# Four instructions change places in one software-pipelined attention step

## The chip, the cores and the metric

The kernel runs on one core of one Trainium2 chip, in a single launch. The metric is the device time of that launch in microseconds (us). A core has five engines with queues of their own, which run in order and meet only at semaphores: TensorE (PE; its weight loads are listed apart as PEld), VectorE (DVE), ScalarE (ACT), GpSimd (POOL) and SyncE (SP), which here only issues transfers.

## The reference, cut to what matters

A batch of 16 sequences of 128 tokens and 128 features goes through two layers. Each is a residual pair of an attention and a feed-forward part. The change touches only the first attention, which is itself two attentions in a row:

```
# side attention (one head): the side input is key and value
q    = x + emb[stage]
p    = softmax(q @ side.T)
y    = p @ side
# causal attention with 16 heads of width 8
q, k = rope(y @ Wq.T), rope(y @ Wk.T);  v = y @ Wv.T
a    = softmax(causal(q @ k.T / sqrt(8))) @ v
x    = x + a @ Wo.T
```

After it come a gated feed-forward network with a mixture of 8 experts, and the second layer. Everything is float32 but a few operands that are split into bf16 parts.

## The kernel before, in words

Of the span, the first attention takes roughly the first 145 us. Its 16 sequences go through a software pipeline that is written out by hand: each engine has a loop over the step t, and in one step it works on several sequences at different depths. In step t TensorE works on

- c = t: the side attention's weighted sum of c+1 (its transposed probabilities `pts` from the previous transposition, then the product with `vs`, L431), the projections to q, k and v of sequence c (L400, L404), and the side scores of c+2 (L445);
- h = t-1: the scores of 16 heads, in four groups of 4 heads that stand in four row groups of the array (`scores`, L337). They serve only to find the row maxima, on VectorE (`maxima`, L780);
- e = t-2: the transposition of those maxima (`turn_maxima`, L377), which ScalarE spreads by head into `nmbd` (`spread_maxima`, L645);
- m = t-3: the scores again, transposed (`turned`, L342), on top of the bounds from `nmbd` (`bounds`, L348); ScalarE takes their exponentials into `pth` (`exps`, L638) and GpSimd zeroes what lies above the diagonal (`below`, L272);
- o = t-4: the values weighed by `pth` (`values`, L362 to 365) and the sums of `pth` (`sums`, L359); both are 16 products of 32 columns in four column groups (L354), in two parts of bank 7;
- u = t-5: the output projection (`result`, L371), after VectorE has divided values by sums (`weighed`: a reciprocal of 128x128, L786, and a product into `aot`, L789). VectorE then adds the result to x (`added`, L793).

The order on an engine is the order of the code, and nothing else sorts it. Four hand-overs between engines matter below:

- bank 0 holds, one after another, the side scores, the transposed probabilities `pn`, and the side output y. ScalarE copies the second to `pts` (L680) and the third to `yts` (L683). The side scores of the next sequence (L445) wait for the copy `yts`, since they overwrite the bank.
- L431 waits for `pts`, which stands in ScalarE's queue behind two exponentials.
- the second half of `scores` (groups 2 and 3) waits until VectorE has read groups 0 and 1 out of the same two banks: eight `maxima` instructions.
- `bounds` of the second half waits for all four copies of `nmbd`.

In the first steps (up to t = 3) `turn_over` adds products of zeros to fill TensorE (L330). After the loop over t TensorE finishes the last sequences in a hand-written tail (L537 to 572), mixed with the first products of the feed-forward network.

Of the kernel before, what the change touches and what calls it, by code (L numbers as in the profile page):

```python
# [11 lines left out]
ACT = mybir.ActivationFunctionType  # L12
AX = mybir.AxisListType.X

P = 128
# [58 lines left out]
def layer0(nc, D, on, mask_loads):  # L74
# [101 lines left out]
    def is_in(b):  # L176
        return 0 <= b < B
# [148 lines left out]
    def _(pe):  # L326
# [52 lines left out]
        for t in range(-2, B + 1):  # L379
# [41 lines left out]
                pe.transpose(bank[0][:, 0:P], pn[:, (c + 1) % 2, :], ident[:, :]).then_inc(a_ptp, 1)  # L421
            if t == B:
                break
            if is_in(o):
                values(o)
            if is_in(c + 1):
                if c <= 3:
                    turn_over(1)
                ge(pe, a_pt, c + 2)
                ge(pe, s_vs[(c + 1) % 2], 16 * ((c + 1) // 2 + 1))  # L430
                pe.matmul(bank[0][:, 0:P], vs[:, (c + 1) % 2, :], pts[:, (c + 1) % 2, :], start=True, stop=True).then_inc(a_ytp, 1)  # L431
                if c <= 3:
                    turn_over(3)
            if is_in(u):
                result(u)
            if is_in(e):
                turn_maxima(e)
            if is_in(o):
                sums(o)
            if is_in(c + 2):  # L440
                if c + 2 == FIRST:
                    pe.wait_ge(s_in[1], 32)
# [92 lines left out]

        load.wait(pe, "gated")
        turn_maxima(B - 2)  # L537
        values(B - 4)
        result(B - 5)
        sums(B - 4)  # L540
        turn_maxima(B - 1)
        bounds(B - 2, 2)
# [79 lines left out]
    def _(act):  # L622
# [26 lines left out]
        for t in range(-1, B + 1):  # L649
# [27 lines left out]
            if is_in(c + 1):  # L677
                ge(act, a_ptp, c + 2)
                ge(act, a_ytp, c)
                act.activation(pts[:, q, :], bank[0][:, 0:P], ACT.Copy).then_inc(a_pt, 1)  # L680
                ge(act, a_ytp, c + 2)
                ge(act, a_vp, c)
                act.activation(yts[:, q, :], bank[0][:, 0:P], ACT.Copy).then_inc(a_yt, 1)  # L683
            if t == 0:
                act.wait_ge(s_ident, 16)
                act.activation(identb[:, :], ident[:, :], ACT.Copy).then_inc(a_bits, 1)
                act.wait_ge(s_own, 16)
            if is_in(e):
                spread_maxima(e)


        def gelu(t, w):
# [71 lines left out]
    def _(dve):  # L764
# [30 lines left out]
        for t in range(-1, B + 1):  # L795
            c, h, u = t, t - 1, t - 5
            if is_in(c + 1):
                q = (c + 1) % 2
                ge(dve, a_s, c + 2)
                ge(dve, a_exp, c)  # L800
                dve.tensor_reduce(nmc[:, q:q + 1], bank[0][:, 0:P], AX, ALU.max, negate=True).then_inc(a_max, 1)  # L801
            if is_in(u):
                weighed(u)
            if t == 1:
                dve.wait_ge(s_causal, 16)
            if is_in(h):
                maxima(h, 0)
                maxima(h, 1)
            if is_in(c + 1):
                ge(dve, a_exp, c + 2)  # L810
                ge(dve, a_pn, c)
                dve.reciprocal(rc[:, q:q + 1], sumc[:, q:q + 1]).then_inc(a_rec, 1)
            if is_in(c):
                if c == 0:
                    dve.wait_ge(s_rope0, 16)
                ge(dve, a_qk, c + 1)
                ge(dve, a_rope, c)
                dve.tensor_tensor(rtmp[:, :, :], bank[2].rearrange("p (j s) -> p j s", j=4), rope0[:, :, :],
                                  ALU.mult).then_inc(a_rt, 1)
                ge(dve, a_rt, c + 1)  # L820
                ge(dve, a_st, 4 * (c - 3))
                ge(dve, a_qbd, c - 3)
                dve.tensor_tensor(qkr[:, c % 4, :, :], rtmp[:, 0:4:2, :], rtmp[:, 1:4:2, :], ALU.add).then_inc(a_rope, 1)  # L823
            if is_in(h):
                maxima(h, 2)
                maxima(h, 3)
            if is_in(u):
                added(u)

        def hidden(t, w):  # L830
            ge(dve, b_gel[w], t + 1)
# [118 lines left out]
                dve.tensor_tensor(sc[:, t % 2, 4 * j:4 * j + 4, :], c2t[:, t:t + 1, :].to_broadcast([P, 4, P]),  # L950
                                  spread(t)[j].rearrange("p (e s) -> p e s", e=4), ALU.mult).then_inc(c_sc, 1)

        weighed(B - 4)
        added(B - 4)
        weighed(B - 3)
        load.wait(dve, "mixture")
# [669 lines left out]
```

## Time and profile before

| | |
|---|---|
| time, median of 3 runs | 421.11 us (420.61 to 421.41) |
| the profiled execution: time | 420.97 us |
| the profiled execution: span from first to last instruction | 419.2 us |
| mean granted TensorE clock | 0.977 of full speed |
| busy share of the span: PE, DVE, ACT, POOL | 92%, 57%, 43%, 35% |
| first start of the head scores (L337), last start | 20.1 us, 140.6 us |
| pace of a step from t = 5 on (two neighbouring starts of L445) | 7.98 us (81.72 and 89.69) |

PE's busy share is the modelled length of pipelined products, so it says little about spare time. What matters is which wait ends last within a step. The rows below are from the timeline view: start, length from the first start to the last end, engine, line, operation, tiles, count, and in brackets the idle time before it with what ended it. Two neighbouring rows of an engine may overlap, since an instruction starts while the one before it drains.

### The profile page before, as it was taken

To read this page: it belongs to the slowest core of one execution; us is meant where nothing else is said; L and a number is where in the kernel's file an instruction comes from. 1 tells how busy PE (TensorE), PEld (TensorE's weight loads), DVE (VectorE), ACT (ScalarE), POOL (GpSimd) and SP (SyncE) were. 2 spreads that over 40 slices of the span, in tenths; PEclk is the share of its full clock that TensorE was granted. 3 is DMA by queue.
4 is the path that set the end of the run, shared out by engine and by line. 5 is a ranking of instruction groups with operands and counts; after the bars stand their busy time and mean duration, and the time that the engine had idled before them with its cause. 6 is when DMAs were issued, how large, how long until landed. Compare 5 with 4: busy or idle time off the path is not lost.

```text
span 419.2 us, 10883 instructions
## 1 busy us (share of the span) xinstructions
PE 387.3 (92%) x3699; PEld 298.7 (71%) x3699; DVE 240.5 (57%) x1045; ACT 181.5 (43%) x565; POOL 146.0 (35%) x347
## 2 busy tenths in 40 slices
PE   5988899999999898999999999899799999999796
PEld 2544556555555488999999978777567777777685
DVE  3176687787788653222225537875346777776445
ACT  1325666666665642222352532101245555554354
POOL 1247778777767540000020141030023333333310
PEclk8699999999999999999999999999889999999999
DMA  8220000000185112444434400000000000000002
GB/s 269 72 106 12 10 8 9 15 9 8 22 278 179 39 41 75 152 152 139 137 107 149 151 2 2 0 2 2 0 2 0 3 2 1 3 2 0 2 25 77
DMA packets 18743, 23.69 MB, mean 57 GB/s; under 512 B 3042, under 2 KB 10370, under 8 KB 18690
## 3 DMA queue, kind: packets, MB, share of 16 engines
q1 hardware_dynamic: 17538, 21.83, 16.3%
q10 hardware_dynamic: 1152, 1.18, 0.9%
q8 instruction: 30, 0.49, 0.5%
q14 instruction: 23, 0.19, 0.2%
HBM read 21.96 MB, written 1.05 MB: 55 GB/s over the span
## 4 chain that ended last, share of the span: by engine, by line
PE 58%; issue 16%; DVE 12%; POOL 7%; ACT 5%; DMA 1%; POOLq 1%; SPq 0%; DVEq 0%; ACTq 0%
PE ps L458 14%; PE ps L465 7%; PE ps L527 6%; PE ps L337 6%; DVE nsh L780 5%; PE ps L354 4%; POOL rs L1111 3%; PE ps L1171 3%; DVE rdn L786 2%; POOL qk L1104 2%; PE ps L431 2%; ACT pth L638 2%; PE ps L512 2%; PE ps L330 2%; PE ps L445 1%
## 5 line engine op out<-in xcount | busy, mean ns | idle before, releaser
L780 DVE CUSTOM_DVE_ANT_0 nsh<-causal,ps 128x128 f32<-128x128 f32 x256 | 55.8, 283 | 8.5 <-PE ps L337 7.1
L833 DVE TENSOR_TENSOR hid<-gel,ps 128x512 f32<-128x512 f32 x32 | 22.0, 687 | 58.0 <-ACT gel L695 58.0
L695 ACT ACTIVATE gel<-ps 128x512 f32<-128x512 f32 x32 | 19.1, 597 | 61.4 <-PE ps L458 61.4
L638 ACT ACTIVATE pth<-ps 128x512 f32<-128x512 f32 x64 | 34.5, 596 | 23.0 <-PE ps L342 22.9
L272 POOL TENSOR_SCALAR_AFFINE_SELECT pth<-pth 128x512 f32<-128x512 f32 x64 | 39.3, 640 | 10.6 <-ACT pth L638 9.8
L337 PE MATMUL ps<-kbd,qkr 32*128 32x512 f32 x128 | 36.1, 636 | 5.9 <-DVE nmh L780 5.9
L1104 POOL TENSOR_TENSOR qk<-rtm 128x256 f32<-128x256 f32 x16 | 11.6, 727 | 73.3 <-DVE rtm L1410 73.3
L458 PE MATMUL ps<-xx,swi 128*128 128x128 f32 x256 | 31.7, 277 | 1.5 <-DVE hid L833 1.5
L527 PE MATMUL ps<-we,sc 128*128 128x128 f32 x256 | 32.8, 281 | 0.0
L458 PE MATMUL ps<-xx,ewi 128*128 128x128 f32 x256 | 31.8, 277 | 0.8 <-issue 0.8
L258 POOL TENSOR_SCALAR kbd<-qkr,own 128x128 f32<-128x128 f32 x64 | 22.7, 374 | 28.3 <-DVE qkr L823 28.3
L342 PE MATMUL ps<-qbd,qkr 32*128 32x512 f32 x128 | 32.3, 612 | 0.0
L458 PEld LDWEIGHTS ps<-xx,ewi 128*128 128x128 f32 x256 | 29.8, 192 | 2.4 <-issue 2.3
L527 PEld LDWEIGHTS ps<-we,sc 128*128 128x128 f32 x256 | 29.8, 191 | 2.4 <-issue 1.1
L458 PEld LDWEIGHTS ps<-xx,swi 128*128 128x128 f32 x256 | 29.9, 192 | 1.9 <-issue 1.9
L310 POOL TENSOR_SCALAR est<-est,wgt 128x128 f32<-128x128 f32 x12 | 4.2, 375 | 74.2 <-DVE wgt L858 74.2
L400 PEld LDWEIGHTS ps<-yts,wqk 128*128 128x128 f32 x128 | 16.3, 200 | 11.4 <-issue 11.4
L950 DVE TENSOR_TENSOR sc<-c2t,ps 128x512 f32<-128x512 f32 x32 | 20.5, 682 | 5.1 <-PE ps L512 3.6
L264 POOL TENSOR_SCALAR qbd<-qkr,own 128x128 f32<-128x128 f32 x64 | 22.7, 380 | 0.0
L780 DVE DVE_READ_ACCUMULATOR2_ANT nmh<- 128x1 f32 x256 | 21.2, 83 | 0.0
L316 POOL TENSOR_SCALAR gbd<-gst,own 128x128 bf16<-128x128 bf16 x24 | 8.4, 377 | 35.9 <-ACT gst L717 35.9
L801 DVE TENSOR_REDUCE nmc<-ps 128x1 f32<-128x128 f32 x16 | 4.7, 291 | 27.2 <-PE ps L445 27.2
(187 smaller groups left out, 882.4 us busy)
## 6 DMA issues: line engine op xcount, KB each, us to landing
ewi<-in_ewi SPq DMA_DIRECT2D x32, 256.0 KB, 2.8
ewo<-in_ewo SPq DMA_DIRECT2D x16, 256.0 KB, 3.4
mk<-in_masks SPq DMA_DIRECT2D x16, 64.5 KB, 1.8
vs<-in_v SPq DMA_DIRECT2D x16, 64.0 KB, 1.8
out_dram<-fin SPq DMA_DIRECT2D x8, 128.0 KB, 1.8
xx<-in_xt SPq DMA_DIRECT2D x1, 768.0 KB, 8.3
kt<-in_kt SPq DMA_DIRECT2D x1, 768.0 KB, 9.8
wsub<-in_wsub SPq DMA_DIRECT2D x1, 516.0 KB, 3.8
```

The costliest lines, as they stand in the source:

```text
L258: ins = pool.tensor_scalar(kbd[:, c % 2, j, :], qkr[:, c % 4, 1, :], own[:, 0, j:j + 1], 1.0, ALU.mult, ALU.mult)
L264: ins = pool.tensor_scalar(qbd[:, c % 4, j, :], qkr[:, c % 4, 0, :], own[:, 0, j:j + 1], 1.0, ALU.mult, ALU.mult)
L272: pool.affine_select(part, part, pattern=[[0, HQ], [1, P]], compare_op=ALU.is_ge, fill=0.0, base=0, channel_multiplier=-1).then_inc(a_se, 1)
L337: pe.matmul(bank[3 + g % 2], qkr[32 * g:32 * g + 32, h % 4, 0, :], kbd[32 * g:32 * g + 32, h % 2, :, :], start=True, stop=True).then_inc(a ...
L342: pe.matmul(turned_bank(m, g), qkr[32 * g:32 * g + 32, m % 4, 1, :], qbd[32 * g:32 * g + 32, m % 4, :, :], start=False, stop=True).then_in ...
L458: ins = pe.matmul(room[2 * w + j][:, c * P:(c + 1) * P], wi[:, j, c * P:(c + 1) * P], xx[:, 1, t, :], start=True, stop=True)
L465: ins = pe.matmul(room[4 + t % 2][:, w * P:(w + 1) * P], w_out[:, c, :], hid[:, t % 2, w, c * P:(c + 1) * P], start=(c == 0), stop=(c == F ...
L527: ins = pe.matmul(to, sc[:, t % 2, e, :], load["we"][:, e * P:(e + 1) * P], start=False, stop=(e == NE - 1))
L638: act.activation(pth[:, m % 2, HQ * g:HQ * (g + 1), :], turned_bank(m, g).rearrange("p (j q) -> p j q", j=HQ), ACT.Exp, scale=-1.0).then_i ...
L780: ins = dve.tensor_tensor_reduce(nsh[:, g % 2, j, :], causal[:, :], bank[3 + g % 2][:, j * P:(j + 1) * P], 1.0, -3 * NEG, ALU.add, ALU.min ...
L833: dve.tensor_tensor(hid[:, t % 2, w, :], gel[:, w, :], room[2 * w + 1], ALU.mult).then_inc(b_hid[w], 1)
L950: dve.tensor_tensor(sc[:, t % 2, 4 * j:4 * j + 4, :], c2t[:, t:t + 1, :].to_broadcast([P, 4, P]), spread(t)[j].rearrange("p (e s) -> p e s ...
```

## The change

Nothing is added or removed; instructions keep their operands and their semaphores and change places in three queues.

- PE, in each step: `turn_maxima(e)`, `result(u)`, `values(o)` and `sums(o)` now stand together, in that order, behind the transposition of `pn`; the product with `vs` comes after them, and the next side scores right behind it. Before, `values` stood ahead of that product and `result`, `turn_maxima` and `sums` between it and the side scores.
- ACT, in each step: `spread_maxima(e)` comes between the copies `pts` and `yts`; before, it came behind `yts`.
- DVE, in each step: `weighed` comes at the end of the step that makes its sums, behind `added`; before, it came in the next step, between the reduction for the side softmax (`nmc`, L801) and the head maxima.
- In the tail, `result(B - 5)` goes ahead of `values(B - 4)`, and VectorE's `weighed(B - 4)` is now part of the loop.

```diff
@@ TensorE, step t
             if is_in(o):
                 values(o)
+                sums(o)
...
-            if is_in(u):
-                result(u)
-            if is_in(e):
-                turn_maxima(e)
-            if is_in(o):
-                sums(o)
@@ TensorE, step t, ahead of values(o)
+            if is_in(e):
+                turn_maxima(e)
+            if is_in(u):
+                result(u)
@@ ScalarE, step t
                 act.activation(pts[:, q, :], bank[0][:, 0:P], ACT.Copy).then_inc(a_pt, 1)
-                ge(act, a_ytp, c + 2)
-                ge(act, a_vp, c)
-                act.activation(yts[:, q, :], bank[0][:, 0:P], ACT.Copy).then_inc(a_yt, 1)
...
             if is_in(e):
                 spread_maxima(e)
+            if is_in(c + 1):
+                ge(act, a_ytp, c + 2)
+                ge(act, a_vp, c)
+                act.activation(yts[:, q, :], bank[0][:, 0:P], ACT.Copy).then_inc(a_yt, 1)
@@ VectorE, step t
-            if is_in(u):
-                weighed(u)
...
             if is_in(u):
                 added(u)
+            if is_in(u + 1):
+                weighed(u + 1)
```

On TensorE, in a step of the steady part, from the transposition of `pn` to the next side scores; `pth,vz` are the values, `pth,heads` the sums, `pts,vs` the side output, `aot,wo` the result, `identb,mx` the maxima, `kt,qts` the side scores. Before:

```order
L421 MATMUL ps<-ident,pn 128x128 [waits a_pn]
L354 MATMUL ps<-pth,vz 32x128 [waits a_aot,a_v,a_se]
L354 MATMUL ps<-pth,vz 32x128 x15
L431 MATMUL ps<-pts,vs 128x128 [waits s_vs1,a_pt]
L371 MATMUL ps<-aot,wo 128x128 [waits a_x,a_v,a_aot]
L377 MATMUL ps<-identb,mx 128x128 [waits a_rt,a_nb,a_lo]
L354 MATMUL ps<-pth,heads 32x128 x16
L445 MATMUL ps<-kt,qts 128x128 [waits a_yt,a_qt]
```

And now, on TensorE at the same place (the lines moved by a few, L431 is L436 and L445 is L444):

```order
L421 MATMUL ps<-ident,pn 128x128 [waits a_pn]
L377 MATMUL ps<-identb,mx 128x128 [waits a_rt,a_nb,a_lo]
L371 MATMUL ps<-aot,wo 128x128 [waits a_x,a_v,a_aot]
L354 MATMUL ps<-pth,vz 32x128 [waits a_aot,a_v,a_se]
L354 MATMUL ps<-pth,vz 32x128 x15
L354 MATMUL ps<-pth,heads 32x128 x16
L436 MATMUL ps<-pts,vs 128x128 [waits s_vs1,a_pt]
L444 MATMUL ps<-kt,qts 128x128 [waits a_yt,a_qt]
```

The three pieces that stood between the side output and the next side scores moved ahead of the side output, so that these two now stand next to each other.

On ScalarE, in a step of the steady part, from the second pair of exponentials to the next step's side exponential; before:

```order
L638 ACTIVATE pth<-ps 128x512 [waits a_st] x2
L680 ACTIVATE pts<-ps 128x128 [waits a_ytp,a_ptp]
L683 ACTIVATE yts<-ps 128x128 [waits a_vp,a_ytp]
L645 ACTIVATE nmbd<-ps,own 128x128 [waits a_st,a_mt]
L645 ACTIVATE nmbd<-ps,own 128x128 x3
L654 ACTIVATE pc,sumc<-ps,nmc 128x128 [waits a_max]
```

And now, on ScalarE at the same place:

```order
L637 ACTIVATE pth<-ps 128x512 [waits a_st] x2
L679 ACTIVATE pts<-ps 128x128 [waits a_ytp,a_ptp]
L644 ACTIVATE nmbd<-ps,own 128x128 [waits a_st,a_mt]
L644 ACTIVATE nmbd<-ps,own 128x128 x3
L689 ACTIVATE yts<-ps 128x128 [waits a_vp,a_ytp]
L653 ACTIVATE pc,sumc<-ps,nmc 128x128 [waits a_max]
```

The four copies of `nmbd` moved ahead of `yts`.

On VectorE, at the border of two steps (the next step's head maxima follow); before:

```order
L793 TENSOR_TENSOR xx<-ps,xx 128x128 [waits a_ow]
L801 TENSOR_REDUCE nmc<-ps 128x1 [waits a_exp,a_s]
L786 RECIPROCAL rdn<-ps 128x128 [waits a_dn]
L789 TENSOR_TENSOR aot<-ps,rdn 128x128 [waits a_ow,a_rd]
L780 ISA nsh,nmh<-causal,ps 128x128 [waits a_lo,a_hm,a_hs]
```

And now, on VectorE at the same place:

```order
L793 TENSOR_TENSOR xx<-ps,xx 128x128 [waits a_ow]
L786 RECIPROCAL rdn<-ps 128x128 [waits a_dn]
L789 TENSOR_TENSOR aot<-ps,rdn 128x128 [waits a_ow,a_rd]
L801 TENSOR_REDUCE nmc<-ps 128x1 [waits a_exp,a_s]
L780 ISA nsh,nmh<-causal,ps 128x128 [waits a_lo,a_hm,a_hs]
```

The reciprocal and the product behind it moved ahead of `nmc`, from between `nmc` and the head maxima.

## Rows read from the trace of the kernel before

**Rows 1.** The profile's page, granted TensorE clock in 40 slices of 10.5 us, tenths.

```profile
PEclk8699999999999999999999999999889999999999
```

**Rows 2.** Timeline of PE, one steady step, t = 9: start, length, line, tiles.

```profile
81.72 0.49 PE L445 MATMUL ps<-kt,qts 128*128 128x128 f32 x2
82.14 0.39 PE L348 MATMUL ps<-nmbd,minus 32*128 32x512 bf16 x2
...
82.73 0.62 PE L337 MATMUL ps<-kbd,qkr 32*128 32x512 f32 x2
...
85.44 0.70 PE L337 MATMUL ps<-kbd,qkr 32*128 32x512 f32 x2 [0.42 <-DVE nmh L780]
...
86.77 1.08 PE L354 MATMUL ps<-pth,vz 128*32 128x128 f32 x32
87.99 0.49 PE L431 MATMUL ps<-pts,vs 128*128 128x128 f32 x2
88.31 0.39 PE L371 MATMUL ps<-aot,wo 128*128 128x128 f32 x2
...
88.68 1.08 PE L354 MATMUL ps<-pth,heads 128*32 128x128 f32 x32
89.69 0.49 PE L445 MATMUL ps<-kt,qts 128*128 128x128 f32 x2
```

**Rows 3.** Timeline of ACT, the same step.

```profile
87.65 0.28 ACT L680 ACTIVATE pts<-ps 128x128 f32<-128x128 f32 x1
88.51 0.28 ACT L683 ACTIVATE yts<-ps 128x128 f32<-128x128 f32 x1 [0.58 <-PE ps L431]
88.79 1.14 ACT L645 ACTIVATE nmbd<-ps,own 128x128 bf16<-128x128 bf16 x4
```

**Rows 4.** Timeline of DVE, the beginning of that step.

```profile
82.24 0.29 DVE L801 TENSOR_REDUCE nmc<-ps 128x1 f32<-128x128 f32 x1 [1.19 <-PE ps L445]
82.45 0.94 DVE L786 RECIPROCAL rdn<-ps 128x128 f32<-128x128 f32 x1
...
83.64 0.28 DVE L780 CUSTOM_DVE_ANT_0 nsh<-causal,ps 128x128 f32<-128x128 f32 x1
```

**Rows 5.** Timeline of PE, t = 4: head scores, second passes of the first and start of the second half.

```profile
43.33 0.62 PE L337 MATMUL ps<-kbd,qkr 32*128 32x512 f32 x2
...
45.76 0.70 PE L337 MATMUL ps<-kbd,qkr 32*128 32x512 f32 x2 [0.16 <-DVE nmh L780]
```

**Rows 6.** Timeline of ACT, t = 2 and 3.

```profile
31.84 0.28 ACT L680 ACTIVATE pts<-ps 128x128 f32<-128x128 f32 x1 [1.52 <-PE ps L421]
...
39.85 0.28 ACT L680 ACTIVATE pts<-ps 128x128 f32<-128x128 f32 x1
...
41.41 1.14 ACT L645 ACTIVATE nmbd<-ps,own 128x128 bf16<-128x128 bf16 x4 [0.43 <-PE ps L377]
42.43 0.39 ACT L654 ACTIVATE pc<-ps,nmc 128x128 f32<-128x128 f32 x1
```

**Rows 7.** Timeline of PE, t = 2 and 3.

```profile
34.59 0.39 PE L348 MATMUL ps<-nmbd,minus 32*128 32x512 bf16 x2 [0.96 <-ACT nmbd L645]
...
42.70 0.39 PE L348 MATMUL ps<-nmbd,minus 32*128 32x512 bf16 x2 [1.05 <-ACT nmbd L645]
```

**Rows 8.** Timeline of PE, t = 14 and 15.

```profile
125.34 0.70 PE L337 MATMUL ps<-kbd,qkr 32*128 32x512 f32 x2 [0.42 <-DVE nmh L780]
...
129.98 0.39 PE L348 MATMUL ps<-nmbd,minus 32*128 32x512 bf16 x2 [0.31 <-ACT nmbd L645]
...
133.04 0.70 PE L337 MATMUL ps<-kbd,qkr 32*128 32x512 f32 x2 [0.17 <-DVE nmh L780]
...
136.99 0.39 PE L348 MATMUL ps<-nmbd,minus 32*128 32x512 bf16 x2 [0.31 <-ACT nmbd L645]
```

**Rows 9.** Timeline of PE in the tail: values and sums without another instruction between them.

```profile
145.62 1.08 PE L354 MATMUL ps<-pth,vz 128*32 128x128 f32 x32
146.52 1.06 PE L354 MATMUL ps<-pth,heads 128*32 128x128 f32 x32
```

More of the change, by code:

```diff
@@ L537, in _ @@
         turn_maxima(B - 2)
+        result(B - 5)
         values(B - 4)
-        result(B - 5)
         sums(B - 4)
@@ L951, in scaled @@
                                   spread(t)[j].rearrange("p (e s) -> p e s", e=4), ALU.mult).then_inc(c_sc, 1)
-        weighed(B - 4)
         added(B - 4)
```

## The prediction

> **What bounds the kernel now.** I read the page first: the granted clock is at its upper level (2.4 GHz) all through the first attention but for its beginning [rows 1]. Then the timeline of one step of that attention, engine by engine, since only the order inside a step changes. The reader is to see there where TensorE stands still and what ends it.
>
> A steady step lasts 7.97 us, from one start of the side scores (81.72) to the next (89.69) [rows 2]. I cut it at S = 85.44, where the second half of the head scores starts.
>
> Leg one goes from S to the side scores and lasts 4.25. TensorE works through it in its own order: the values from 86.77, the product with `vs` at 87.99, result and maxima from 88.31, the sums from 88.68. Only one stop lies in it: the product with `vs` starts 0.06 after the copy `pts` has ended (87.65 + 0.28 = 87.93) [rows 2, 3]. The copy `yts` is over at 88.79, 0.9 before the side scores that need its bank, so its way to ScalarE and back costs nothing: result, maxima and sums cover it.
>
> Leg two goes from the side scores to the next S and lasts 85.44 - 81.72 = 3.72. VectorE ends it: the row of the second half has 0.42 idle, ended by `nmh` [rows 2]. Its queue is nmc (82.24), the reciprocal and product (82.45 to 83.64, that is 1.19), then eight maxima [rows 4].
>
> So TensorE waits once per step on a chain in which 1.19 us of VectorE's work for another sequence stands. The change takes that out. The question is what stands there next, and what the new order uncovers.
>
> **Leg two after the change.** nmc is directly followed by the maxima, but these also need the first half of the head scores. Its second passes start at 82.73, 1.01 after the side scores [rows 2]. What follows, if VectorE is free, is in step t = 4, where nothing is weighed yet: second passes at 43.33, the second half at 45.76, so 2.43 [rows 5]. The leg becomes 1.01 + 2.43 = 3.44, a gain of 0.28, not 1.19. More than the idle 0.42 cannot go in any case.
>
> **Leg one after the change.** Result and maxima now stand ahead of the values; they take 88.68 - 88.31 = 0.37 [rows 2]. The values start at S + 1.33 + 0.37 = 1.70. The sums follow 0.90 later (145.62 to 146.52 [rows 9]), at 2.60. What stands behind the sums starts 1.01 after them (88.68 to 89.69 [rows 2]): the product with `vs`, at 3.61. `pts` has long been there (S + 2.49), so the old stop is gone. ScalarE starts `yts` 0.52 after that product (87.99 to 88.51 [rows 2, 3]), at 4.13, and ends it at 4.41. It is free then: its four copies of `nmbd`, now ahead, run from S + 2.49 and take 1.14 [rows 3], to 3.63.
>
> Then TensorE must take notice, with nothing between. For that I have two rows: 0.06 from the end of `pts` to its product, and 0.15 from the end of `nmbd` in t = 3 (41.41 + 1.14 = 42.55) to `bounds` (42.70) [rows 6, 7]. I take 0.15, because `bounds` waited there for the condition that its code names second, as the side scores do with `yts`; the product with `vs` names `pts` first. The side scores come at S + 4.56; the leg is 0.31 longer. Before, 0.9 of cover was there; now the hand-over stands bare.
>
> The step is 4.56 + 3.44 = 8.00, so 0.03 longer. With 0.06 instead of 0.15 it is 0.06 shorter. The pieces 0.37, 0.90 and 1.01 are taken out of other neighbours, where the array changes between whole and 32-column products at other places; I give them 0.1 to either side. Bounds per step are thus -0.15 and +0.15, the value +0.03. There are ten such steps, t = 4 to 13 (t = 4 has no result yet; I count it with them): +0.3, between -1.5 and +1.5.
>
> The reciprocal, now at the end of its step, waits for the sums (2.60 + 1.06 = 3.66 [rows 9]) and is through 1.19 later, at 4.85. Queued behind it is nmc, due 0.52 after the side scores (81.72 to 82.24 [rows 2, 4]), at 5.08. That fits with 0.2 to spare, and behind nmc the maxima would bear another 0.9 of delay, since they wait for the head scores. `added` gets its result earlier. GpSimd's queue does not change, nor SP's; the transfer of `vs` is released by the product with `vs`, which moves by 1.1 within a step of 8 and has two buffers.
>
> The Trainium skill (TensorE: Matmul & The Clock Gate, table at its top) says that TensorE may pull a weight load ahead of products in flight. By it the weights of the side scores would lie ready and the hand-over would be near the shorter of the two figures; no run here shows it for a load behind a wait.
>
> **The steps where the gain is.** In t = 2 and 3 `bounds` at the step's end waits for `nmbd`: 0.96 and 1.05 idle [rows 7]. There `nmbd` stood behind `yts`, behind `turn_maxima`, and that behind products of zeros. Now it starts at the end of `pts`, and `yts` follows. Four copies take 1.02 to the next start (41.41 to 42.43 [rows 6]). In t = 3: `pts` 39.85 + 0.28, + 1.02 = 41.15, `yts` to 41.43, side scores at 41.58, `bounds` 0.42 later (81.72 to 82.14 [rows 2]) at 42.00 instead of 42.70: 0.70. In t = 2, from 31.84: 33.99 instead of 34.59: 0.60. The side scores themselves come later, yet what follows hangs on `bounds` and the head scores behind it.
>
> In t = 14 there are no side scores any more. `bounds` came at 129.98, S + 4.64 [rows 8], behind `nmbd`. Now `nmbd` is done at S + 3.63, and `bounds` stands behind the product with `vs`: 3.61 + 0.42 = 4.03. Gain 0.61. In t = 15 that product is gone too; `bounds` was at 136.99 - 133.04 = 3.95 [rows 8]. `nmbd` follows the exponentials, which leave ScalarE at about S + 2.3 (87.65 - 85.44 = 2.21 is where `pts` stood [rows 2, 3]); + 1.14 + 0.15 = 3.6. Gain 0.35. In the tail behind it the same chain through GpSimd's maxima parts remains; I count nothing.
>
> **Sum.** -0.60 - 0.70 + 0.3 - 0.61 - 0.35 = -1.96, against the profiled execution 420.97: 419.0. Its span is 419.2, and I let what lies around it stand. The median of the runs lies 0.14 higher, 421.11, so runs should give 419.1. Of the unknowns, the notice of `yts` could be shorter, which is worth 0.9 over ten steps; I lean a little to that side and say 418.9. What follows the first attention is dense on TensorE and only moves forward.
>
> **Rivals.**
> - The steady steps gain as well: the hand-over costs 0.06 and the moved pieces join more smoothly, -0.12 each. 419.0 - 10 x 0.15 = 417.5. For it speaks that the array changes shape twice less in a step; against it, that no row shows the pieces in this company.
> - The hand-over takes nearly all: the step loses 0.2, because each piece meets its array change and its own waits anew. 419.0 + 10 x 0.17 = 420.7, no change that can be told.
> - Slower: the bare hand-over grows. Place: between the product with `vs` and the side scores. From +0.23 per step on (2.26 over ten) the gain of the ends is used up; at +0.4 it is 420.97 - 2.26 + 4.0 = 422.7. It would take TensorE having to fill its queue anew behind the stop, so that `bounds` and the head scores also come late. Against it: in t = 3, where `bounds` was stopped, the head scores' second passes came 0.63 after it (42.70 to 43.33), in a steady step 0.59 (82.14 to 82.73) [rows 2, 5, 7].
> - The clock falls: at each step TensorE stands still about 0.6 in one piece, where it was 0.42 before. One slice in the attention at half clock [rows 1] would cost several us and make it slower. Against it: stops of 1.05 left the clock at its upper level [rows 1, 7]. The Trainium skill (TensorE: Matmul & The Clock Gate, section on why this matters for kernels) warns of idle gaps between bursts of products; by that rule the sum would be the slower one only if the gaps of this step counted.
> - The side copy is stuck behind `nmbd` in every step: ScalarE's queue is in order. By the times above `nmbd` ends 0.5 before `yts` is due, so no.
>
> **How the numbers follow.** About 0.2% (0.84 us) is what a measurement of this kernel can tell from no change. The forecast has 0.58, the gain in steady steps 0.22, hardly any change 0.13, the grown hand-over 0.05, a fallen clock 0.02. Faster is the first two: 0.80; same 0.13; slower 0.07. The likeliest time is 418.9; the range from 417.2 to 420.5 takes in the first rival and most of the second.
>
> **What would show it.** Right: starts of the side scores about 8.0 apart with `yts` starting more than 0.9 after `nmbd`'s third copy; the idle before the second head scores ended still by `nmh`, but shorter, about 0.15 to 0.45; a new idle of about 0.6 before the side scores, ended by `yts`; `bounds` in t = 2 and 3 with little idle. Wrong: a step under 7.85 or over 8.15, nmc later than 0.6 behind the side scores, or the span of the stages after the attention changed by more than 0.5.

## The result and the profile after

| | before | changed |
|---|---|---|
| median of 5 runs | 421.41 us (420.61 to 423.57) | 416.34 us (415.61 to 420.09) |
| profiled execution: time, span | 420.97, 419.2 | 420.09, 418.3 |
| first attention: from the first start of the second head scores to the last | 116.90 | 112.68 |
| pace of a steady step | 7.98 | 7.86 |
| idle before the up products with expert weights | 0.8 | 2.9 |

The ratio is 0.9885, with a 95% interval from 0.9838 to 0.9933. The kernel is faster, as forecast, but by about 5 us where 2.2 were forecast, and the time lies below the range. The profiled execution of the changed kernel is the longest of its five; the others lie between 415.61 and 416.35. So its own end is a poor guide, and the stages have to be read one by one.

The granted clock of the changed kernel, in slices of 10.5 us, answers to [rows 1]:

```profile
PEclk9699999999999899999999999999889999999999
```

The attention is again at the upper level (2.4 GHz), but for its beginning and one slice at its very end; in the steady steps, from 46 to 125 us, the mean granted clock is 1.00 of full speed.

The timeline of TensorE in the steady step t = 9 answers to [rows 2] (start, length, line, tiles, idle with what ended it). The first and the last row are starts of the second half of the head scores:

```profile
82.45 0.70 PE L337 MATMUL ps<-kbd,qkr 32*128 32x512 f32 x2
...
83.52 0.33 PE L421 MATMUL ps<-ident,pn 128*128 128x128 f32 x1
...
84.11 1.08 PE L354 MATMUL ps<-pth,vz 128*32 128x128 f32 x32
85.00 1.06 PE L354 MATMUL ps<-pth,heads 128*32 128x128 f32 x32
85.99 0.49 PE L436 MATMUL ps<-pts,vs 128*128 128x128 f32 x2
86.94 0.46 PE L444 MATMUL ps<-kt,qts 128*128 128x128 f32 x2 [0.46 <-ACT yts L689]
87.33 0.39 PE L348 MATMUL ps<-nmbd,minus 32*128 32x512 bf16 x2
87.33 0.70 PE L337 MATMUL ps<-kbd,qkr 32*128 32x512 f32 x2
...
87.87 0.59 PE L337 MATMUL ps<-kbd,qkr 32*128 32x512 f32 x2
...
90.30 0.70 PE L337 MATMUL ps<-kbd,qkr 32*128 32x512 f32 x2
```

From S = 82.45 the product with `vs` comes at S + 3.54, the side scores at S + 4.49, and the next S 3.36 after them. The new stop is there, 0.46, and `yts` ends it. The old one before the second head scores, 0.42 in [rows 2], shows no idle any more.

ScalarE in the same step answers to [rows 3]:

```profile
84.66 0.28 ACT L679 ACTIVATE pts<-ps 128x128 f32<-128x128 f32 x1
84.82 1.16 ACT L644 ACTIVATE nmbd<-ps,own 128x128 bf16<-128x128 bf16 x4
86.52 0.28 ACT L689 ACTIVATE yts<-ps 128x128 f32<-128x128 f32 x1 [0.54 <-PE ps L436]
```

`yts` ends at 86.80 and the side scores start 0.14 later. `nmbd` starts 0.16 after the start of `pts`, not 0.28 after it: one copy starts while the one before it still drains.

VectorE answers to [rows 4]:

```profile
86.13 0.96 DVE L786 RECIPROCAL rdn<-ps 128x128 f32<-128x128 f32 x1 [0.57 <-PE ps L354]
...
87.44 0.29 DVE L801 TENSOR_REDUCE nmc<-ps 128x1 f32<-128x128 f32 x1
88.49 0.29 DVE L780 CUSTOM_DVE_ANT_0 nsh<-causal,ps 128x128 f32<-128x128 f32 x1 [0.77 <-PE ps L337]
...
90.16 0.08 DVE L780 DVE_READ_ACCUMULATOR2_ANT nmh<- 128x1 f32 x1
```

The division now runs beside TensorE's stop and the side scores behind it, nmc comes 0.50 after the side scores, and the first maxima wait 0.77 for the head scores. VectorE still sets the start of the second half, though no idle is shown there: the last `nmh` ends at 90.24, TensorE is busy with the bounds until 90.21, and the second half starts at 90.30.

In t = 3 (ScalarE and TensorE, answering to [rows 6, 7]):

```profile
38.45 0.28 ACT L679 ACTIVATE pts<-ps 128x128 f32<-128x128 f32 x1
38.60 1.16 ACT L644 ACTIVATE nmbd<-ps,own 128x128 bf16<-128x128 bf16 x4
39.61 0.33 ACT L689 ACTIVATE yts<-ps 128x128 f32<-128x128 f32 x1
```

```profile
40.08 0.46 PE L444 MATMUL ps<-kt,qts 128*128 128x128 f32 x2 [0.16 <-ACT yts L689]
40.47 0.39 PE L348 MATMUL ps<-nmbd,minus 32*128 32x512 bf16 x2
```

From `pts` to `bounds` it is 2.02; it was 2.85 (39.85 to 42.70). The wait for `nmbd` is gone; a short one for `yts`, 0.16, stands ahead of the side scores. In t = 14 and 15 (TensorE, answering to [rows 8]):

```profile
121.73 0.70 PE L337 MATMUL ps<-kbd,qkr 32*128 32x512 f32 x2
...
125.70 0.39 PE L348 MATMUL ps<-nmbd,minus 32*128 32x512 bf16 x2
...
128.67 0.70 PE L337 MATMUL ps<-kbd,qkr 32*128 32x512 f32 x2
...
132.18 0.39 PE L348 MATMUL ps<-nmbd,minus 32*128 32x512 bf16 x2
...
135.24 0.70 PE L337 MATMUL ps<-kbd,qkr 32*128 32x512 f32 x2 [0.20 <-DVE nmh L780]
```

`bounds` now come 3.97 and 3.51 after the second head scores, against 4.64 and 3.95, and neither waits.

So the first attention gained 116.90 - 112.68 = 4.22. Its first and last starts of the second half are, before:

```profile
23.15 1.13 PE L337 MATMUL ps<-kbd,qkr 32*128 32x512 f32 x4 [0.65 <-DVE nmh L780]
...
140.05 0.70 PE L337 MATMUL ps<-kbd,qkr 32*128 32x512 f32 x2 [0.20 <-DVE nmh L780]
```

In the changed kernel the last one is the row of 135.24 above, and the first is

```profile
22.56 1.13 PE L337 MATMUL ps<-kbd,qkr 32*128 32x512 f32 x4 [0.65 <-DVE nmh L780]
```

The start gave another 0.6 (22.56 against 23.15). Yet the span is only 0.9 shorter: behind the attention this execution gave the rest back, 1.3 in the attention's tail and 2.6 in the gated stage. First, the clock in the tail: a table of stretches (length; busy time of PE, PEld, DVE, ACT and POOL; granted clock; DMA share; GB/s) has the tail of the attention at

```profile
136.00:141.00 5.00, 5.00 (x80) 3.78 (x80) 2.57 (x18) 2.60 (x8) 1.59 (x4) 0.66 0.18 43
```

and there the values take 1.94 instead of 1.08 (136.75). Second, the gated stage. Its up products with expert weights show (busy, mean ns, idle before and what ended it; first the changed kernel, then the one before):

```profile
L457 PE MATMUL ps<-xx,ewi 128*128 128x128 f32 x256 | 31.9, 278 | 3.0 <-issue 2.9
```

```profile
L458 PE MATMUL ps<-xx,ewi 128*128 128x128 f32 x256 | 31.8, 277 | 0.8 <-issue 0.8
```

These products wait for an expert's weights; their load starts when the expert two before it is done and its buffer is free. "issue" means that the profile shows nothing that ended the wait; that it was the transfer is tested below.

### The profile page after: what moved, and what is told of

Read it like the earlier page. It is cut to its first block, busy times and chain, and to the rows that moved or that the text cites. A ratio compares the mean times of both kernels' runs of the same rounds, so it can differ in the third digit from the quotient of the medians.

```text
span 418.3 us, 10881 instructions
## 1 busy us (share of the span) xinstructions
PE 387.4 (93%) x3697; PEld 301.3 (72%) x3699; DVE 241.6 (58%) x1045; ACT 180.0 (43%) x565; POOL 146.3 (35%) x347
## 4 chain that ended last, share of the span: by engine, by line
PE 63%; issue 15%; DVE 9%; POOL 7%; ACT 3%; DMA 1%; POOLq 1%; SPq 0%; DVEq 0%; ACTq 0%
PE ps L457 14%; PE ps L354 8%; PE ps L337 7%; PE ps L464 7%; PE ps L526 6%; DVE nsh L780 4%; POOL rs L1110 3%; PE ps L1170 3%; POOL qk L1103 2%; PE ps L511 2%; PE ps L444 2%; PE ps L436 2%; DMA kt<-in_kt 1%; PE ps L330 1%; DVE nmh L780 1%
## 5 line engine op out<-in xcount | busy, mean ns | idle before, releaser
L786 DVE RECIPROCAL rdn<-ps 128x128 f32<-128x128 f32 x16 | 15.3, 958 | 11.8 <-PE ps L354 11.8
```

## The experiments

All legs are read in a steady step, cut as in the prediction. "Attention" is the stretch from the first to the last start of the second head scores. Ratios are to runs of the kernel before on the same chip in the same session; its median there was 422.52 for the first four experiments, 422.55 for the next four and 421.20 for the last three.

| kernel | leg one | leg two | step | attention | median us | ratio (95%) |
|---|---|---|---|---|---|---|
| before | 4.25 | 3.72 | 7.98 | 116.90 | | 1 |
| changed, again | 4.49 | 3.36 | 7.86 | 112.68 | 418.94 | 0.9916 (0.9888 to 0.9944) |
| division back | 4.49 | 3.69 | 8.19 | 115.97 | 421.82 | 0.9986 (0.9961 to 1.0012) |
| maxima early alone | 4.20 | 3.72 | 7.93 | 114.05 | 419.89 | 0.9937 (0.9916 to 0.9958) |
| result late | 4.22 | 3.36 | 7.58 | 110.13 | 416.26 | 0.9847 (0.9816 to 0.9878) |
| ScalarE's order back | 4.49 | 4.10 | 8.59 | 122.48 | 427.84 | 1.0121 (1.0088 to 1.0154) |
| before, no reload | 4.26 | 3.72 | 7.98 | 116.92 | 419.71 | 0.9938 (0.9916 to 0.9961) |
| changed, no reload | 4.49 | 3.36 | 7.86 | 112.68 | 415.32 | 0.9829 (0.9799 to 0.9858) |
| sums in the stop | 4.10 | 3.39 | 7.50 | 109.52 | 415.92 | 0.9832 (0.9790 to 0.9874) |
| order of the waits | 4.40 | 3.39 | 7.80 | 111.90 | 416.10 | 0.9887 (0.9824 to 0.9950) |
| division alone | 4.26 | 3.45 | 7.71 | 114.31 | 418.54 | 0.9931 (0.9904 to 0.9959) |
| side scores after | cut is moved | | 7.08 | 104.33 | 407.87 | 0.9686 (0.9636 to 0.9735) |

**The changed kernel again**, without an edit.

> The changed kernel itself, again. Theory A (the steps of the first attention are shorter than forecast: about -0.12 us in each of t = 4 to 13, -1.7 in t = 2 and 3 together, -1.2 in t = 14 and 15): the attention ends about 4.2 us earlier in every execution, whatever the clock does at the start, and the time is 416 to 417 us. Rival B (the gain beyond the forecast comes from outside the steps: a shorter stretch at 1.2 GHz at the start, other landing times of the expert weights): the steps are as in the profile, but the time scatters by 3 us between executions, and the mean gain is 2 to 3 us. The tail's dip of the granted clock, seen at 137 to 140 us in the changed kernel's profile, is by A an accident that isn't there again; if it belongs to the change, it is there again.

The attention took the same 112.68 and the clock kept its level in the tail, so the tail's 1.3 does not come with the change each time. The gated stage waited 2.7 for expert weights once more. The median is 3.58 below that of the kernel before, and at 418.94 it is above the 416 to 417 expected: the steps are as in theory A, while the times scatter as in rival B.

**The division back** between nmc and the maxima, the rest as changed.

```diff
@@ VectorE, changed kernel
+            if is_in(u):
+                weighed(u)
...
             if is_in(h):
                 maxima(h, 0)
...
-            if is_in(u + 1):
-                weighed(u + 1)
```

> The changed kernel with VectorE's part undone: the division stands again between the side softmax's maximum and the head maxima. Theory A: the leg from the side scores to the second half of the head scores goes back to 3.72 us (VectorE's queue ends it again), while the leg before stays at 4.49, so a step is 8.2 us, 0.35 longer than the changed kernel's 7.86; over ten steps +3.5, about 420 us. Rival: the division was never what counted, only the earlier maxima are: about 416.5.

```profile
89.79 0.46 PE L444 MATMUL ps<-kt,qts 128*128 128x128 f32 x2 [0.46 <-ACT yts L689]
...
93.48 0.70 PE L337 MATMUL ps<-kbd,qkr 32*128 32x512 f32 x2 [0.42 <-DVE nmh L780]
```

Leg two went from 3.36 to 3.69, the step to 8.19, and 3.3 of the attention's 4.22 were gone; by the times no gain can be told any more. The rest of the change costs 0.21 per step in the steady part (8.19 against 7.98); only the division's move pays for it.

**The maxima early alone**: the kernel before, with `turn_maxima` behind the transposition of `pn` and `spread_maxima` ahead of `yts`.

```diff
@@ TensorE, kernel before
+            if is_in(e):
+                turn_maxima(e)
             if is_in(o):
                 values(o)
...
             if is_in(u):
                 result(u)
-            if is_in(e):
-                turn_maxima(e)
@@ ScalarE
-                ge(act, a_ytp, c + 2)
-                ge(act, a_vp, c)
-                ...yts
...
             if is_in(e):
                 spread_maxima(e)
+            if is_in(c + 1):
+                ge(act, a_ytp, c + 2)
+                ge(act, a_vp, c)
+                ...yts
```

> The kernel before with only the side work moved: the transposition of the maxima right behind that of pn on TensorE, and nmbd ahead of yts on ScalarE. Result and sums stay behind the product with vs, the division stays where it was. Theory A: t = 2 and 3 gain 1.7 us, t = 14 and 15 some 0.9, a steady step 0.06 (7.92 us), in sum about -3.1: 418.0. No stop stands in front of the side scores here, so from these to the second passes of the first head scores it should be 1.01 us again, as in the kernel before, and not the 0.93 of the changed kernel. Rival: the steady part carries the gain; then this is 420 or slower, since yts now stands behind nmbd.

The attention is 2.85 shorter, so much of the 4.22 comes without the rest, 2.3 of it in t = 2, 3, 14 and 15 (the ten steps between have 0.055 each). It also shows something that I had not seen in the rows of before: with `nmbd` early, `bounds` and the first head scores start together behind the side scores:

```profile
87.31 0.49 PE L445 MATMUL ps<-kt,qts 128*128 128x128 f32 x2
87.73 0.39 PE L348 MATMUL ps<-nmbd,minus 32*128 32x512 bf16 x2
87.74 0.70 PE L337 MATMUL ps<-kbd,qkr 32*128 32x512 f32 x2
```

In the kernel before, behind the side scores of 89.69 [rows 2], the same two rows are

```profile
90.11 0.39 PE L348 MATMUL ps<-nmbd,minus 32*128 32x512 bf16 x2
90.20 0.70 PE L337 MATMUL ps<-kbd,qkr 32*128 32x512 f32 x2
```

There `nmbd` ended at 88.79 + 1.14 = 89.93 [rows 3], 0.18 before `bounds`: with no idle shown, it was only just in time, and the head scores came 0.09 behind.

**The result late**: the changed kernel with the result in the stop behind the product with `vs` (on VectorE the division ahead of the sum with x).

```diff
@@ TensorE, changed kernel
-            if is_in(u):
-                result(u)
             if is_in(o):
                 values(o)
                 sums(o)
...
+            if is_in(u):
+                result(u)
             if is_in(c + 2):
```

> The changed kernel with the output projection moved into the stop in front of the side scores (behind the product with vs), and VectorE's division ahead of the addition. Theory A: the stop of about 0.6 us there is idle time, so the projection's 0.22 us cost nothing in it, the product with vs comes 0.22 earlier and with it all that follows: a step of 7.64 us, -2.0 over nine steps, 414.4. Rival: the stop is not free, because TensorE uses it to fill its queue (then from the side scores to the second passes of the first head scores it is 1.01 again): a step of 7.72, 415.1; if the projection's own wait stands in the way, no gain.

The step was 7.58, 0.28 shorter, and the stop shrank from 0.46 to 0.23: the result's work in the stop costs nothing. The attention gained 2.55 on the changed kernel, but at 416.26 the time stayed above the 414.4 expected; the gated stage of this profile waited 3.2 for weights.

**ScalarE's order back**: the changed kernel with `yts` ahead of `nmbd`.

```diff
@@ ScalarE, changed kernel
                 ...pts
+                ge(act, a_ytp, c + 2)
+                ge(act, a_vp, c)
+                ...yts
...
             if is_in(e):
                 spread_maxima(e)
-            if is_in(c + 1):
-                ge(act, a_ytp, c + 2)
-                ge(act, a_vp, c)
-                ...yts
```

> The changed kernel, but on ScalarE the copy yts stands ahead of the four copies of nmbd again; TensorE and VectorE keep the new order. Theory: the hand-over at the side scores leaves its leg as it is (4.49 from the start of the second head scores to the side scores), but nmbd then ends last: yts starts 4.07 after that start, nmbd 0.28 later, it takes 1.14 and TensorE needs 0.14 to notice, so bounds come at 5.63 instead of 4.88, the head scores behind them and the maxima as well. Step 7.86 + 0.75 = 8.6; the first attention 10 x 0.75 + about 0.6 in each of t = 2, 3 and 14, so 9 us longer than in the changed kernel, median about 426, slower than before by 1%. Rival: ScalarE's order is of no account since VectorE bounds the second leg, step 7.86, median as the changed kernel, 417 to 419.

It measured 8.59 per step and 1.2% slower than before. `bounds` wait, and the head scores with them:

```profile
92.53 0.46 PE L444 MATMUL ps<-kt,qts 128*128 128x128 f32 x2 [0.46 <-ACT yts L682]
93.56 0.39 PE L348 MATMUL ps<-nmbd,minus 32*128 32x512 bf16 x2 [0.57 <-ACT nmbd L644]
```

So a bare hand-over can make this change a loss, as the slower rival had it, but through `nmbd`; the move on ScalarE prevents it.

**The pair without reloading**: both kernels without the loads of expert weights for sequences 2 to 15, which are then computed with the weights of the first two.

```diff
-        for t in range(2, B):
-            expert(t)
...
-                pe.wait_ge(s_ew[t % 2], 48 * (t // 2 + 1))
+                pe.wait_ge(s_ew[t % 2], 48)
```

> The kernel before, without the loads of the expert weights for sequences 2 to 15 (these sequences are computed with the weights of the first two, so that part of the result is left out). The gated stage no longer waits for a transfer. Theory: the stage, 100.04 from the first up product to the last down product in the profile before, is a little shorter, 98 to 100, and the runs of one kernel scatter less. This is the one half of a pair; what counts is its distance to the changed kernel with the same loads left out.

> The changed kernel, with the same loads left out as in the kernel before of the pair. Theory: what the changed kernel gave back in the gated stage (102.60 and 101.83 in two profiles against 100.04) was late landing of expert weights. Then the stage is equal in both kernels of the pair within 0.3, and the changed one is shorter by what the first attention gains, 4.2, and what its start differs: median 4 to 4.6 below the other. Rival: the stage is longer behind a shorter attention for another reason (the work of other engines that it overtakes); then it stays 1.5 to 2.5 longer than in the other kernel of the pair, and the distance is 2 to 3.

The same group of up products, first in the kernel before, then in the changed one:

```profile
L456 PE MATMUL ps<-xx,ewi 128*128 128x128 f32 x256 | 31.4, 276 | 0.0
```

```profile
L455 PE MATMUL ps<-xx,ewi 128*128 128x128 f32 x256 | 31.4, 276 | 0.0
```

No idle is left, and from the first up product to the first spread weights behind the stage it is 98.31 (148.66 to 246.97) and 98.32 (145.84 to 244.16). The medians are 419.71 - 415.32 = 4.39 apart: the attention's 4.2 comes through. In the two profiles of the changed kernel the gated stage gave it back by waits that go with these loads. A shorter attention does not cause this by itself: in the shortest of all versions (the last below) these products waited 0.3, and in the longest ("ScalarE's order back") 3.2.

**The sums in the stop**: the changed kernel with `sums` behind the product with `vs`.

```diff
             if is_in(o):
                 values(o)
-                sums(o)
...
+            if is_in(o):
+                sums(o)
             if is_in(c + 2):
```

> The changed kernel, but on TensorE the sums stand behind the product with vs, in the stop ahead of the side scores; maxima, result and values stay ahead of that product. Theory: the product with vs comes 2.55 after the start of the second head scores, the sums 0.37 later, the side scores 0.99 behind them at 3.91; nmbd is through at 3.5 and yts at 3.7, noticed at 3.84, so TensorE no longer stops there. As there is no stop, TensorE can't run ahead in it, and the second passes of the head scores come 1.01 after the side scores again instead of 0.93; second leg 3.44, step 7.35 to 7.4. The reciprocal starts at about 4.05, its product at 5.04, nmc at 5.3, just ahead of the maxima. First attention about 5 us shorter than in the changed kernel, median about 413. Rival to the run-ahead: the 0.93 comes from what the neighbours are, not from the stop; it stays 0.93 and the step is 7.3. Second rival: the late division and nmc delay the maxima or the side softmax, step 7.6 or more.

```profile
83.00 1.08 PE L354 MATMUL ps<-pth,vz 128*32 128x128 f32 x32
84.01 0.49 PE L435 MATMUL ps<-pts,vs 128*128 128x128 f32 x2
84.42 1.08 PE L354 MATMUL ps<-pth,heads 128*32 128x128 f32 x32
85.44 0.49 PE L445 MATMUL ps<-kt,qts 128*128 128x128 f32 x2
85.86 0.39 PE L348 MATMUL ps<-nmbd,minus 32*128 32x512 bf16 x2
85.86 0.70 PE L337 MATMUL ps<-kbd,qkr 32*128 32x512 f32 x2
```

Two things in this expectation were wrong. The first leg is 4.10, not 3.91. From the values to a product of 128 columns is 1.01, where values to sums is 0.89; from there to the sums it is 0.41, not 0.37, and from these to the side scores 1.02, not 0.99. The joints together cost 0.19 more. That the array's change of shape is the reason, two there and back in a step instead of one, fits but was not tested by itself. And my theory that TensorE must stand still to "run ahead" falls: there is no stop here, yet `bounds` and head scores start together, and the second passes come 0.96 after the side scores. Of the 0.08 between 1.01 and 0.93, 0.05 is `nmbd` being early (here and in "maxima early alone") and 0.03 goes with the stop that the changed kernel has; the next run has a stop too, and there it is 0.96. At 415.92 the time is above the 413 expected; the gated stage of this profile waited 3.2.

**The order of the waits**: the changed kernel with the two conditions of the side scores named in the other order.

```diff
-                ge(pe, a_qt, c + 3)
-                ge(pe, a_yt, c + 2)
+                ge(pe, a_yt, c + 2)
+                ge(pe, a_qt, c + 3)
```

> The changed kernel with one edit: ahead of the side scores the code names the wait for yts first and the wait for qts second, where it was the other way. Theory of the prediction, that the condition named second is noticed later: the side scores then start 0.06 after the end of yts instead of 0.14, leg one 4.41 instead of 4.49, step 7.78, the whole 0.8 shorter, which the times can hardly tell and the trace can. Rival: the order of the names is of no account, and the notice depends on how long TensorE has stood still; it stays 0.14 and the step 7.86.

```profile
85.48 0.28 ACT L689 ACTIVATE yts<-ps 128x128 f32<-128x128 f32 x1 [0.54 <-PE ps L436]
```

```profile
85.81 0.49 PE L444 MATMUL ps<-kt,qts 128*128 128x128 f32 x2 [0.37 <-ACT yts L689]
```

The notice is 0.05 (85.76 to 85.81), where it was 0.14. The attention is 0.78 shorter, as expected, visible in the trace and not in the times. The step gained 0.06 and not 0.09, since the second passes went back to 0.96.

**The division alone**: the kernel before with `weighed` at the end of VectorE's step.

```diff
@@ VectorE, kernel before
-            if is_in(u):
-                weighed(u)
...
             if is_in(u):
                 added(u)
+            if is_in(u + 1):
+                weighed(u + 1)
...
-        weighed(B - 4)
```

> The kernel before with one part of the change: the reciprocal and its product stand at the end of VectorE's step, TensorE and ScalarE keep their old order. Theory: leg one stays 4.25. The sums start at 3.24, the reciprocal 1.13 later, nmc follows its product at 5.7 instead of 4.8; the second passes end at 5.9, so the maxima hardly wait. pc then ends at 6.4 and the two exponentials behind it at 7.5, and bounds of the other half wait for them; second leg about 3.5, step 7.75 to 7.8; nothing is gained in t = 2 and 3 and nearly nothing in 14 and 15. First attention 2 shorter than before, median 420 to 421. Rival: with the sums late the division pushes nmc and with it the maxima and exponentials by its whole 0.9, step 8.3 to 8.6, slower than before by 1%: then the move of the sums is what makes the division's move possible.

```profile
86.92 0.49 PE L445 MATMUL ps<-kt,qts 128*128 128x128 f32 x2
...
90.36 0.70 PE L337 MATMUL ps<-kbd,qkr 32*128 32x512 f32 x2
```

The step was 7.71. Leg two measured 3.45, and the prediction's figure was 3.44. VectorE had no room left, since nmc is followed at once by the maxima:

```profile
88.26 0.28 DVE L801 TENSOR_REDUCE nmc<-ps 128x1 f32<-128x128 f32 x1
88.56 0.29 DVE L780 CUSTOM_DVE_ANT_0 nsh<-causal,ps 128x128 f32<-128x128 f32 x1
```

So the move of the sums was not needed for the division's move. The two parts alone, 2.85 ("maxima early alone") and 2.59 here, add up to more than the 4.22 of the whole change, and this step is shorter than the changed kernel's 7.86: what else the change does, result and sums ahead of the product with `vs`, costs more in the steady steps than it brings. A kernel with these two parts and without the rest was not run.

**The side scores after**: a version that goes on from "result late".

```diff
@@ TensorE: from the end of step t to step t + 1
-            if is_in(c + 2):
-                ...side scores of c + 2
...
                 turned(m, 2)
                 turned(m, 3)
+            if is_in(c + 1):
+                ...side scores of c + 1
@@ VectorE: nmc between maxima(h, 0) and maxima(h, 1)
@@ ScalarE: pc behind exps(m, 0) and exps(m, 1)
```

> A version that goes on from the one with the result in the stop. The side scores go behind bounds, the first half of the head scores and the first turned scores, so that these stand in the stop; on VectorE nmc goes between the two groups of four maxima of the first half, on ScalarE pc behind the two exponentials. Theory: bounds start 0.33 after the result, 3.93 from the start of the second head scores, the second passes at 4.47, the first maxima at 5.09; with nmc among the maxima the next start comes at 7.15. TensorE has side scores, projections and bounds of the other half between, which end at about 7.2, so it then waits hardly anywhere. Step 7.15 to 7.25 against 7.58, the first attention 4 us shorter, median about 412.5. Rival: nmc and with it the side softmax come too late for the transposition of pn, which then stops TensorE; step 7.5 or more, nothing gained.

```profile
82.15 0.70 PE L337 MATMUL ps<-kbd,qkr 32*128 32x512 f32 x2
...
83.32 0.49 PE L397 MATMUL ps<-kt,qts 128*128 128x128 f32 x2
```

The head scores now start ahead of the side scores. The step is 7.08, a little under the forecast, and no row of TensorE in it shows idle. At 407.87 it beats both kernels and lies under the 412.5 expected. Of the 8.4 to "result late" 5.8 are the attention (110.13 - 104.33); the rest lies outside it, and the gated stage waited 0.3 here and 3.2 there.

## Why the prediction was wrong

**What held.** The cut was right: the idle of leg two goes with the division ("division alone": 3.45 where 3.44 was forecast), and the side scores get a bare hand-over that `yts` ends. Its notice of 0.15 measured 0.14, and the reason given (which condition the code names second) stood the test. The Trainium skill (TensorE: Matmul & The Clock Gate, table at its top) says that TensorE may pull a weight load ahead of products in flight. The side scores' load shows nothing of that: in the changed kernel's trace it starts at 86.91, 0.11 after the end of `yts` and 0.03 before its product, and in the kernel before, where `yts` had ended 0.9 earlier, together with its product (89.69). So the wait need not be what holds it up. The gain in t = 2, 3, 14 and 15 is there. In t = 2 and 3 nearly all of it comes from the early maxima (0.80 and 0.93 in "maxima early alone", of 0.81 and 0.92), and not from ScalarE's order alone: with that undone 0.54 and 0.53 stay, so the earlier transposition on TensorE carries more than half. In t = 14 and 15 the early maxima alone give half (0.36 and 0.20, of 0.77 and 0.44). The slower rivals did not come: no row of the steady step shows the hand-over growing, and the clock stayed at 1.00 in these steps.

**What failed: the sum of the steady step.** The step that failed is the one that says "The step is 4.56 + 3.44 = 8.00, so 0.03 longer". It measured 4.49 + 3.36 = 7.85. The rival "the steady steps gain as well", with its -0.12 each, has the number that came, but that is in part luck: its hand-over of 0.06 took 0.14, its smoother joints gave 0.06, and leg two, which no rival named, gave 0.08. Both terms were taken from rows with other neighbours.

- Leg one: 0.04 of its 0.07 lies between the transposition of `pn` and the values (0.59 instead of the 0.63 that the pieces add up to), the rest at the joints after sums (0.99, not 1.01) and values (0.89, not 0.90) and in the notice. I had set 0.1 to either side for these joints and taken the middle.
- Leg two: its 2.43 from the second passes to the next S measured 2.43 (87.87 to 90.30). The 1.01 from the side scores to the second passes measured 0.93; it was no constant. It held 0.05 of lateness of `nmbd`, which the change takes away and whose early end I had worked out myself (S + 3.63), without asking what that does to `bounds`. "Division alone", where `nmbd` stays late, gives 3.45; with `nmbd` early it is 3.36 to 3.39.

Over t = 4 to 13 this is -0.18 once and -0.12 nine times, -1.3, instead of +0.3.

**What was mis-sized: the four steps at the ends.** Forecast -0.60, -0.70, -0.61 and -0.35; measured by the starts of the second head scores -0.81, -0.92, -0.77 and -0.44. The mechanism was right. In t = 3 the sum had 0.28 for `pts` ahead of `nmbd` where 0.15 measured (38.45 to 38.60), the length of a copy where its distance to the next was wanted; and 0.42 from side scores to `bounds` where 0.39 measured; against that, `yts` took 0.33 and not 0.28. The head scores then start with `bounds` instead of behind them.

Together the attention gained 4.22 where 1.96 was forecast. By itself that puts the median at 421.41 - 4.22 = 417.2, the lower edge of the range. The medians differ by 5.07 in one comparison, 422.52 - 418.94 = 3.58 in the next, and 4.39 in the pair without reloading. The interval of the first runs from 2.8 to 6.8 us, so the prediction's 0.2%, what a measurement can tell, was too fine, and these differences can't be told from 4.22. In the profiles, what comes on top is the start (the first second half between 21.62 and 23.80), the waits for weights and the clock; for the runs without a trace that is likely but not shown. "What follows only moves forward" holds in the pair without reloading (98.31 and 98.32 for the gated stage), but a reader of one profile of each kernel would have found 0.9 of 4.2, and would have met one of the prediction's signs of being wrong, later stages that change by more than 0.5: by the pair, most of that is the weights' loads and not the change.

**What stays open.** The clock fell to its lower level (1.2 GHz) for part of the time near 137 to 142 in three profiles of thirteen (changed, maxima early alone, changed without reload), at about 1.5 each. It did not come again in "changed, again", where the attention is identical to 0.01. The longest stop ahead of it, 1.21 before the last `bounds` of the loop (134.66), is as long in the kernel before (139.47), where the clock stayed up. Two of three profiles of the changed order of instructions have the fall and neither of the two of the order before: that is too few to tell whether the change makes it likelier, and I did not find what sets it off. Why the second passes come 0.03 earlier behind a stop that the later-named condition ends isn't settled either.

## What to carry to other kernels

A row without idle may still stand only just behind its condition; before a distance between two rows is used as a constant, look at when each thing it waits for was ready, and ask whether the change moves that. Add up starts to starts, not lengths, wherever an engine lets one instruction begin while the last one drains. And when a wait can't be removed, fill it: the result, then the head scores, put into the stop gave more (the attention from 112.68 to 104.33) than the change itself (from 116.90 to 112.68).

## What the runs showed of the hardware

- The order in which two conditions are named ahead of a product changes how soon TensorE starts after the one that comes last: 0.14 when it is named second, 0.05 when first. The same holds for `bounds`, whose code names the exponentials first and `nmbd` second: 0.06 behind the exponentials in "sums in the stop" (88.52 to 88.58), 0.15 behind `nmbd` in "ScalarE's order back" (93.41 to 93.56).
- On ScalarE a copy can start while the one before it drains: the first of `nmbd` starts 0.16 after the start of `pts`, which takes 0.28 (84.66 to 84.82). The four copies of `nmbd` take 1.01 from the first start to that of the copy behind them (38.60 to 39.61).
- From the start of a group of products of 32 columns (values or sums) to the next such group it is 0.89, and to a product of 128 columns 0.99 to 1.02: standing next to each other saves values and sums about 0.1.
- Without the reloading of expert weights the gated stage is the same to 0.01 in both kernels; with it the up products with expert weights waited between 0.2 and 3.2 in the profiles of the other versions.
